# Attention in twelve steps instead of eight, with six tiles' router inside the attention loop, on 8 cores

**Profile.** How to read it: one execution, slowest core, us unless ns; L and a number is a source line. 1 busy time by engine, 2 the same in 40 slices (tenths; PEclk the granted TensorE clock), 3 DMA queues, 4 the chain that set the end, 5 groups by cost and what they waited for, 6 DMA issues and landing times.

```text
span 225.3 us, 4192 instructions; the slowest of 8 cores (221.2 to 225.3 us)
## 1 busy us (share of the span) xinstructions
PE 188.2 (84%) x1509; PEld 93.9 (42%) x1509; DVE 166.0 (74%) x327; ACT 129.8 (58%) x317; POOL 86.2 (38%) x198
## 2 busy tenths in 40 slices
PE   7676677897988898898989799998799989977880
PEld 7534333433324334234232343344255467864530
DVE  3879987868998998999996235457988993443366
ACT  5147006544866877787898898567329945502140
POOL 7779457415735414724602404590301212001100
PEclk9999975579999999999999999999999999999996
DMA  5018793400000000000000000000000000000000
GB/s 130 15 34 210 170 187 122 110 0 4 3 3 2 0 3 2 3 0 4 2 1 3 2 3 1 0 3 1 0 0 0 0 3 0 0 1 3 0 0 23
DMA packets 8340, 5.91 MB, mean 26 GB/s; under 512 B 2488, under 2 KB 7744, under 8 KB 8320
## 3 DMA queue, kind: packets, MB, share of 16 engines
q1 hardware_dynamic: 6160, 3.74, 6.9%
q10 hardware_dynamic: 1488, 1.05, 1.9%
q0 software_dynamic: 672, 0.86, 1.5%
HBM read 2.27 MB, written 0.13 MB: 11 GB/s over the span
## 4 chain that ended last, share of the span: by engine, by line
PE 42%; DVE 33%; SPq 6%; ACT 5%; issue 5%; POOL 4%; DMA 4%; POOLq 0%; DVEq 0%; ACTq 0%
DVE NP L1299 15%; PE ps L954 9%; SPq L415 6%; PE ps L1032 5%; PE ps L934 5%; PE ps L907 4%; DVE arena L1470 3%; ACT E L733 3%; DVE NM L1299 2%; PE ps L1097 2%; PE ps L857 2%; DMA Qop<-MT 2%; DMA X<-x 2%; DVE st L1238 2%; PE ps L978 2%
## 5 line engine op out<-in xcount | busy, mean ns | idle before, releaser
L733 ACT ACTIVATE E<-ps 128x512 f32<-128x512 f32 (+2 forms) x160 | 80.2, 555 | 39.9 <-PE ps L934 38.5
L1299 DVE TENSOR_REDUCE NP<-ps 128x2 f32<-128x1024 f32 (+3 forms) x56 | 60.8, 1140 | 1.4 <-PE ps L907 0.7
L954 PE MATMUL ps<-E,Vu 128*32 128x512 f32 (+3 forms) x384 | 41.8, 514 | 0.4 <-POOL E L582 0.2
L907 PE MATMUL ps<-Kop,Qop 64*128 64x512 bf16 (+3 forms) x192 | 32.3, 352 | 5.4 <-DVE NP L1299 3.0
L934 PE MATMUL ps<-Qop,Kop 64*128 64x512 bf16 (+3 forms) x192 | 30.7, 344 | 6.4 <-ACT E L733 4.9
L582 POOL TENSOR_SCALAR_AFFINE_SELECT E<-E 128x512 f32<-128x512 f32 x32 | 20.4, 637 | 23.2 <-ACT E L733 23.1
L1299 DVE TENSOR_REDUCE NM<-ps 128x2 f32<-128x1024 f32 (+3 forms) x24 | 24.1, 1044 | 5.1 <-PE ps L914 4.6
L814 ACT ACTIVATE arena<-ps,WG 128x128 f32<-128x128 f32 x72 | 19.8, 384 | 6.3 <-PE ps L1032 3.3
L978 PE MATMUL ps<-Kop,identb 128*128 128x512 bf16 x65 | 18.3, 387 | 4.3 <-DVE NM L1299 2.8
L934 PEld LDWEIGHTS ps<-Qop,Kop 64*128 64x128 bf16 x192 | 8.5, 95 | 30.5 <-ACT E L733 26.4
L509 POOL TENSOR_SCALAR ve<-mv 128x2 f32<-128x2 f32 (+1 forms) x10 | 1.9, 194 | 50.2 <-DVE mv L1241 50.0
(11 more groups left out here) (170 smaller groups left out, 260.6 us busy)
## 6 DMA issues: line engine op xcount, KB each, us to landing
Kop<-arena SPq DMA_DIRECT2D x12, 96.0 KB, 3.4
Qop<-arena POOLq DMA_DIRECT2D x6, 96.0 KB, 3.2
Qop<-arena ACTq DMA_DIRECT2D x6, 96.0 KB, 3.5
ew<-f_ew SPq DMA_DIRECT2D x1, 512.0 KB, 4.5
w<-b_w SPq DMA_DIRECT2D x2, 256.0 KB, 3.7
Kop<-arena SPq DMA_DIRECT2D x12, 32.0 KB, 2.8
X<-x SPq DMA_DIRECT2D x1, 256.0 KB, 4.5
X<-x ACTq DMA_DIRECT2D x1, 256.0 KB, 4.9
```

The costliest lines, as they stand in the source:

```text
L733: act.activation(dst, src.rearrange("p (x q) -> p x q", x=len(heads)), ACT.Exp, scale=SCORE_SCALE).then_inc(s_exp, 1)
L907: last = pe.matmul(ps[:, first + h, j * width:(j + 1) * width], Qop[r, i // GT, PAIR * pair + x, i % GT * P:(i % GT + 1) * P], Kop[r, k0 / ...
L954: last = pe.matmul(ps[col:col + 32, PV_BANK, W5 - width:W5], Vu[:, PAIR * STEPS[s][0] + x, kt, :], E[:, row % ESLOTS, 2 * x + h, W5 - widt ...
L1299: dve.tensor_reduce(to[:, :, heads[0]:heads[-1] + 1, i % GT], ps[:, first:first + 2, 0:len(heads) * (k1 - k0)].rearrange("p h (x w) -> p h ...
```

**Old kernel.**

| | us |
|---|---|
| time, median of 3 runs | 227.1 |
| time of the profiled execution | 227.03 |
| span of the slowest core (core 1), profiled | 225.3 |
| PE busy | 188.2 (84%) |
| DVE busy | 166.0 (74%) |
| ACT busy | 129.8 (58%) |
| POOL busy | 86.2 (38%) |

**Task.**

```python
def attn_a(x, ...):                     # differential attention, 8 heads of two maps, head size 8
    scores = einsum('bhqd,bhkd->bhqk', q, k)
    attn = softmax(scores + causal)     # S = 1024
    w = attn[:, :, 0] - lam * attn[:, :, 1]
    o = einsum('bhqk,bhkd->bhqd', w, v)
    o = o * rsqrt(mean(o * o) + EPS) * (1 - LAMBDA_INIT)
    return o @ Wo.T
def attn_b(batch, ...):                 # linear attention, 2 heads of 64, 128 features, then a ReLU layer 128-512-128
    z = proj - 0.5 * sum(x * x); z = z - max(z); phi = exp(z) / sqrt(m) + FEAT_EPS
    S_kv = running sum of k v; out = num / den, Wo, layer norm, FFN
def ffn(x, router_w, router_b, expert_w, expert_b):   # 8 experts, top one
    probs = softmax(x @ router_w + router_b)
    out_all = einsum('th,ehd->ted', x, expert_w) + expert_b
    return max(probs) * out_all[argmax(probs)]
x = x + attn_a(ln(x), ...)
x = x + ffn(ln(x), ...)
x = x + attn_b(ln(x), ...)
x = x + ffn(ln(x), ...)
```

**Modification.** The attention goes in twelve steps: tiles 0 to 3, then 4 and 5, then 6 and 7, each for all four pairs of heads, with a new ISSUE. A step of two tiles has value products and exponential rows of at most 256 columns (two heads share one item). Its maxima are placed by two DMAs instead of one. The projection, norm and router inside the loop are those of tiles 0 to 5; behind it only those of tiles 6 and 7 are left. The weights of the later layers are loaded after the fourth and fifth placing of maxima instead of the first and second. Behind the loop the tables of positions go, and each engine has a written order. The filler matmuls of that stage go; those of the later stages stay. The sum over experts is three adds that halve instead of a reduction; of tile 7, and of the first of the two tiles in the second mixture layer, VectorE scales and adds the experts straight from PSUM. The scaled store of the values goes from VectorE to ScalarE.

```diff
 ISSUE = (
-    "AAAAAAAATAAAA",
-    "BABAABBTABABAA",
-    "BAPAPABAPPABAHBTTABAPBA",
-    "BAPBAPBAPABABAPABA",
-    "BPABAPABHBPTABAPBAA",
-    "BPBABAABPABHPBAABPABPABAPABHBTBAABPBAA",
-    "BPBAABPBAABPPABAPBAPABHBAABPBTABABPBAA",
-    "BPABPBAABPABAPBABAPBAABPBPBTDBBPB",
-    "BHBPBPBPPBWBPBPBNPBHBXBPBRBCPBPPPH")
-
-
-DD_AT, WO_AT, X_AT, ROUTER_AT = 3, 3, 4, 4
-COPY_AT, COPYX_AT, GATE_AT = 2, 4, 4
-SCALE_D, RES_D, NORM_AT, GATE_D = 1, 2, 3, 4
-
-
-T_P, KV_P = (9, 12, 16, 18), (10, 14, 17, 20)
-PR_P, ST_P = (12, 17, 18, 21, 21), (20, 21, 21, 20, 22, 22)
-COPY_A, SCALE_A, EXP_A = (9, 12, 16, 19), (10, 14, 16, 20), (13, 17, 20, 21, 21)
-STATS_D, NORM_D = (4, 9, 13, 16), (6, 9, 14, 17)
-VA_D, RM_D = (9, 12, 16, 18), (11, 16, 18, 20, 21)
-LAST_POS = 24
-
-WEIGH_D = 0
...
-STEPS = [(pair, half) for half in (1, 0) for pair in range(NPAIR)]
+BLOCKS = ((0, 4), (4, 6), (6, 8))
+STEPS = [(pair, t0, t1) for t0, t1 in BLOCKS for pair in range(NPAIR)]
 LAST = len(STEPS) - 1
-STEP_TILES = {0: range(GT, TB), 1: range(GT)}
+GROUP0_LAST = LAST - NPAIR
...
+for s, (_, t0, t1) in enumerate(STEPS):
+    for i in reversed(range(t0, t1)):
+        if i >= GT:
             GROUPS += [(s, i, heads, 0, W5) for heads in at_once(W5)]
-        k0 = W5 if half == 0 else 0
+        k0 = W5 if i >= GT else 0
         GROUPS += [(s, i, heads, k0, P * (i + 1)) for heads in at_once(P * (i + 1) - k0)]
...
-    keys = STEP_TILES[half][-1] + 1
-    for kt in range(keys):
-        width = min(W5, P * (keys - kt))
+for s, (_, t0, t1) in enumerate(STEPS):
+    for kt in range(t1):
+        width = P * min(t1 - t0, t1 - kt)
...
-        MOE = [(NG, GT, 0, (0, 4), (1, 5), WEIGH_D), (1, OWN, OWN0, (6,), (5,), EH)]
-
-
-        LA_A, LA_B = (6, 4, 6, 4, 6), (7, 5, 7, 5, 7)
+        MOE = [TOKENS, TOKENS[1:]]
+
+
+        LA_A, LA_B = (6, 6, 6, 4, 6), (7, 7, 7, 5, 7)
...
-                pair, half = STEPS[s]
+                pair, c0, c1 = STEPS[s][0], *columns(s)
                 sp.wait_ge(s_ring, RING_AT["T", s] + 1)
-                sp.dma_start(Qop[MROWS, 1 - half, PAIR * pair:PAIR * (pair + 1), :].rearrange("k w (t q) -> k (w t) q", t=GT),
-                             MT[:, s, :]).then_inc(s_m[s], 16)
+                if c1 - c0 == W5:
+                    sp.dma_start(Qop[MROWS, half_of(s), PAIR * pair:PAIR * (pair + 1), :].rearrange(
+                        "k w (t q) -> k (w t) q", q=P), MT[:, s, :]).then_inc(s_m[s], 16)
+                else:
+                    rows = 2 * PARTS * tiles_in(s)
+                    for w in range(PAIR):
+                        sp.dma_start(Qop[MROWS, half_of(s), PAIR * pair + w, c0:c1].rearrange("k (t q) -> k t q", q=P),
+                                     MT[w * rows:(w + 1) * rows, s, :]).then_inc(s_m[s], 16)
...
                 place_maxima(s)
-                if s == 0:
+                if s == 3:
                     later_weights()
-                if s == 1:
+                if s == 4:
                     last_weights()
...
+            def store_values(p):
+
+                act.wait_ge(la["v"], p + 1)
+                if p == 0:
+                    act.wait_ge(la["vz"], 1)
+                for k in range(2):
+                    t = 2 * p + k
+                    last = act.activation(VA[:, t, :, 0:LD],
+                                          ps[:, LA_A[p], WO + k * P:WO + (k + 1) * P].rearrange("p (h d) -> p h d", h=LH),
+                                          ACT.Copy, scale=before[:, t:t + 1])
+                last.then_inc(la["ve"], 1)
+
+            def weigh(k, n, halves=range(2)):
+
+                g, j = place(k, n)
                 f = ffn[k]
-                ng, gt, t0, xbanks, lbanks, de = MOE[k]
-
-                def weigh(n):
-
-                    g, j = n // gt, n % gt
-                    act.wait_ge(f["w"], g + 1)
-                    if n >= RING:
-                        act.wait_ge(f["sum"], n - RING + 1)
-                    for e in range(de, NE):
-                        if e % EH == 0:
-                            act.wait_ge(f["e"], 2 * n + e // EH + 1)
-                        b = 2 * (n % RING) + e // EH
-                        last = act.activation(EO[:, n % RING, e, :], ps[:, b, e % EH * D:(e % EH + 1) * D], ACT.Copy,
-                                              scale=WG[:, g, j, e:e + 1])
-                        if e % EH == EH - 1:
-                            last.then_inc(f["m"], 1)
-
-                if k:
-                    copy_x(k, 0)
-                    gate_exp(k, 0)
-                for n in range(ng * gt):
-                    if ng > 1 and n == COPY_AT:
-                        copy_heads(1)
-                    if ng > 1 and n == COPYX_AT:
-                        copy_x(k, 1)
-                    if ng > 1 and n == GATE_AT:
-                        gate_exp(k, 1)
-                    if k == 0:
-                        pairs_act(2 * n)
-                    if k == 0:
-                        pairs_act(2 * n + 1)
-                    weigh(n)
-                if k == 0:
-                    for at in range(2 * TB, LAST_POS):
-                        pairs_act(at)
-
-            ffn_act(0)
+                act.wait_ge(f["w"], g + 1)
+                if k == 0 and n >= RING:
+                    act.wait_ge(f["sum"], n - RING + 1)
+                for b in halves:
+                    act.wait_ge(f["e"], 2 * n + b + 1)
+                    for e in range(b * EH, (b + 1) * EH):
+                        last = act.activation(EO[:, n % RING, e, :], ps[:, 2 * (n % RING) + b, e % EH * D:(e % EH + 1) * D],
+                                              ACT.Copy, scale=WG[:, g, j, e:e + 1])
+                    last.then_inc(f["m"], 1)
+
+            weigh(0, 0)
+            weigh(0, 1)
+            weigh(0, 2)
+            copy_heads()
+            weigh(0, 3)
+            copy_pair(0)
+            weigh(0, 4, range(1))
+            scale_pair(0)
+            weigh(0, 4, range(1, 2))
+            store_values(0)
+            copy_x(0)
+            weigh(0, 5)
+            exp_pair(0)
+            copy_pair(1)
+            gate_exp(0, 1)
+            scale_pair(1)
+            store_values(1)
+            weigh(0, 6)
+            exp_pair(1)
+            copy_pair(2)
+            scale_pair(2)
+            store_values(2)
+            copy_pair(3)
+            exp_pair(2)
+            scale_pair(3)
+            store_values(3)
+            exp_pair(3)
+            exp_pair(PAIRS)
...
             pe.wait_ge(s_om, 32)
-            ffn_pe(0)
+            pe.wait_ge(s_exp, 2 * len(ITEMS))
+            head_products(LAST, LAST_BANK)
+            experts(0, 0, range(1, 2))
+            biases(0, 1)
+            experts(0, 1)
+            biases(0, 2)
+            experts(0, 2)
+            transpose_heads(1, LAST, HT_BANK)
+            biases(0, 3)
+            experts(0, 3)
+            biases(0, 4)
+            project_heads(1, WO_BANK)
+            experts(0, 4, range(1))
+            transpose_pair(0)
+            experts(0, 4, range(1, 2))
+            project_pair(0)
+            biases(0, 5)
+            norm_products(0)
+            head_x(0, 1, X_BANK[0])
+            experts(0, 5, range(1))
+            feature_products(0)
+            experts(0, 5, range(1, 2))
+            biases(0, 6)
+            head_router(0, 1, ROUTER_BANK)
+            experts(0, 6, range(1))
+            transpose_pair(1)
+            experts(0, 6, range(1, 2))
+            project_pair(1)
+            biases(0, 7)
+            norm_products(1)
+            feature_products(1)
+            experts(0, 7)
+            transpose_pair(2)
+            project_pair(2)
+            state_products(0)
+            state_products(1)
+            norm_products(2)
+            feature_products(2)
+            transpose_pair(3)
+            state_products(2)
+            project_pair(3)
+            state_products(3)
+            norm_products(3)
+            feature_products(3)
+            norm_products(PAIRS)
+            feature_products(PAIRS)
+            state_products(4)
+            state_products(5)
...
+            biases(1, 0)
+            biases(1, 1)
+            keep_busy(6, BUSY_OWN)
+            head_x(1, 0, X_BANK[1])
+            keep_busy(4, BUSY_OWN_X)
+            head_router(1, 0, ROUTER_BANK)
+            experts(1, 0)
+            experts(1, 1)
...
-                xg = X[:, g * GT:(g + 1) * GT, :].rearrange("p a b -> p (a b)")
-                dve.tensor_tensor(xg, ps[:, bank, :], xg, ALU.add).then_inc(done, 1)
+                tiles = TOKENS[g]
+                xg = X[:, tiles[0]:tiles[-1] + 1, :].rearrange("p a b -> p (a b)")
+                dve.tensor_tensor(xg, both(bank)[:, 0:len(tiles) * P], xg, ALU.add).then_inc(done, 1)
...
             def normalise_first():
-                norm_ffn(0, 0, tiles_of(0))
+                norm_ffn(0, 0, TOKENS[0])
                 fence(dve.tensor_scalar(PK, X[:, 0:OWN, :], own[:, 0:1], None, ALU.mult))
```

(146 more changed lines are left out.)

323 lines of the change are left out of this document (109 added, 214 removed).

**After the run.** The kernel now needs 3.7% less time.

The changed kernel takes 220.12 us (median of 4 runs, 218.16 to 220.29) against 227.17 us before (median of 4); the ratio is 0.9629, 95% interval [0.9587, 0.9671]. Ratios here leave out the runs in a slower state of the chip, in which the cores of a die show a lower clock, so they are not the quotients of the medians. The kernel is faster, and by more than was forecast (221.9). The slowest core's span in the profiled execution is 218.3 us (core 6), before 225.3.

The account below looks back on a forecast made before the run. The prediction took VectorE to bound the loop up to its last maximum and TensorE from there. It summed 227.1 + 4 (loop) - 7 (behind it) - 2 (end) = 222, put at 221.9 us, between 216 and 228.

Parts of the forecast that it names:

- the loop 4 us longer: Attention loop: added TensorE and VectorE work, partly absorbed by some 9 us of TensorE idle time, ends it only 4 us later.
- the stretch behind it 7 us shorter: Behind the loop, 148 to 190 us: 7 us off, leaving 35 of 42 us, TensorE's own work there.
- the end 2 us shorter: Very end: eight short steps and one sum replace two halves weighed and two sums, 2 us off.
- The loop, step one: In the loop: two 256-wide value rows replace one 512-wide, about 1.2 us more per head pair, 5 us in all.
- The loop, step two: In the loop: four more VectorE rounds at 0.8 us, 3 us; two more early router tiles, about 2 us on either engine.
- the stall of the second router: Behind the loop: six tiles are weighed at once, without the stall of about 7 us.
- mostly in idle time: Behind the loop: 53 filler matmuls at 379 ns, about two thirds in this stage, go; they stood mostly in idle time.
- The other side: Whole kernel: loop takes full 10 us, ScalarE's value stores eat gain; about 229 us, or 233; slower has chance 0.12.

**Why the prediction was right in its result and wrong in two of its three terms.**

The forecast was 221.9 us in a range from 216 to 228, and faster by over 2% as the likeliest case; the change took 220.12 us, 7.05 less than before. It was the sum of three terms: the loop 4 us longer, the stretch behind it 7 us shorter, the end 2 us shorter. The medians over the cores gave -1.4, -3.7 and -1.5. Two of the three missed, by 5.4 and 3.3 us in opposite directions, so that the number came out close is in good part luck: the forecast had the gain wholly behind the loop.

**The main cause.** The largest single part is the cut of the attention loop into twelve steps: with its new order of the loop, but with four tiles' router and everything behind it as before, it took the time to 223.15 us (ratio 0.9788 [0.9734, 0.9842], where the whole change has 0.9629), and the loop from 122.0 to 117.8 us. With the three halving adds put to it and nothing else, the kernel took 220.97 us, against 220.12 for the whole change. So the six tiles' router, the written order behind the loop, the moved value store, the experts mixed on VectorE and the dropped fillers together add less than 1 us by these medians (the intervals of the ratios overlap): the changed kernel's loop gives back 2 to 3 us for the router of two more tiles, and its stretch behind the loop is 3 us shorter in the median than with the twelve steps and the adds alone (46.6 against 49.7 us).

**The loop, step one: value products of half the width cost 5 us more. Wrong.** The term took the busy time of a shape, divided by its count, as the price of a row (1.07 us for 512 columns, 0.64 for 256). Cutting the rows in two in the kernel before left it at 227.95 us (ratio 0.9983, interval [0.9938, 1.0028]), with 41.3 us of TensorE in 576 matmuls against 41.8 in 384. The quotient is no price because it counts each row to the end of its last matmul (390 ns long by its mean), and TensorE has begun the next work by then. In the changed kernel the quotient of a 256-wide row is still 0.62 us, but the busy times of the value products' four shapes add up to 44.2 us and all of them together are busy for 42.3. At the end of that kernel's loop six such rows, the last of them half as wide, take 2.51 us from their first start to the next work, where the quotients would have 3.6.

**The loop, step two: VectorE's extra rounds cost 3 us, two more tiles' router 2 us. Right in size.** Up to the last maximum VectorE was busy for 90.48 us before and 93.48 with the twelve steps alone (core 1); that part of the loop took 98.1 us and 102.2, 4.1 more. The router of six tiles instead of four cost the loop 2.4 us.

**The loop, the step that was not there.** A step's items (the scores computed again, and their exponentials) wait for all its maxima. The order string puts 20 items behind the last maximum before, 14 of them the last step's own, and 13 in the new one, 8 of them the last step's. That part of the loop, in which VectorE is mostly idle (8.89 us busy of 23.90 before), fell from 23.9 us to 15.6 with the twelve steps alone and to 17.5 in the changed kernel with its longer router. TensorE's work moved with it: 22.15 us in that part became 14.17, and 85.16 us ahead of the last maximum became 92.55. The forecast looked at what the steps add, and let the end of the loop stand; that is the 8 us that turned +4 into -4 for the twelve steps. Six of the seven items fewer are the last step's own, which no order can put ahead of its maxima, and one is the order's; eight steps in a better order were not run.

**Behind the loop: the stall of the second router is worth 7 us. Wrong in size.** ScalarE did work 6.94 us from 160 to 170 us where it had worked 2.93. But that idle time was only partly on the path. With the router of six tiles put in and the old order, reductions and value store kept, the stretch took 49.3 us on the cores that kept a clock of 1.00 against 50.3, 51.8 in the median, and the kernel 227.73 us. In the changed kernel it took 44.7 us on the cores that kept theirs. So at full clock the stretch gained 5.6 us, of which the router of six tiles, with its second part further back and without 18 fillers, gave 1.0. The adds gave about 1.5: with the reduction back, the point behind the last of these sums came 1.6 us later, at a clock of 1.00 on both cores compared, and the whole stretch was 1.2 us longer at a like clock of 0.93. The other 3 us or so go with the written order, the value store on ScalarE, the tile mixed on VectorE and the other dropped fillers, which were not run alone. With twelve steps but four tiles' router, the same adds gave 0.6 us. There the chain of waits goes through the experts' matmuls (23% of it) and little through the sum (7% in the kernel before); with the rest of the change and the reduction back, the reduction was 15% of the chain. A sum by one reduction took 1.81 to 1.83 us in that chain, and by three adds 1.32 to 1.50, where the forecast had 1.9 and 1.1. The Trainium skill's page "VectorE: DVE Perf Modes", section "Rules for kernel authors", says of a reduction on the hot path that it is the slowest operation of this engine and that one should consider restructuring; this case agrees in that the restructured sum is the faster one.

**Fillers "mostly in idle time": true in the main, and yet they were needed.** In the kernel before they took 6% of the chain of waits behind the loop, about 3 us. The forecast let the filler matmuls of this stage go without a price for the clock. Without them TensorE pauses behind the last experts. On core 6 it was busy 1.92 and 1.35 us of two windows of 3 us, and the granted clock was 0.50 (1.2 of 2.4 GHz) for the 6 us that followed. Five of the eight cores took 46.6 to 47.9 us for the stretch behind the loop, the other three 44.7. Ten filler matmuls in the pauses brought all eight to 44.7. The price is 1.9 us in the median; in the time of the whole kernel (219.27 against 220.12 us) it is not clear of the scatter. The Trainium skill's page "TensorE: Matmul & The Clock Gate", section "What's actually happening", describes this as a gate that activity opens and idleness closes, with two rates; the windows here show those two.

**The end: 2 us. Right, a little large.** 30.4 us became 28.9. With the reduction back it was 29.3, so 0.4 come from the adds. The other 1.1 us go with weighing one of two tiles in VectorE's eight short steps while ScalarE weighs the other, which was not run alone.

**The other side.** The way to a slower kernel named a loop that pays all of the added work and value stores on ScalarE that eat the gain. The loop did not pay; what came near was six tiles' router without the new order behind the loop, at 227.73 us.

**What to carry to other kernels.**

In a pipeline where a step's second half waits for the whole of its first, look at what stands behind the last instruction of the engine that bounds it: shorter steps make the part up to there a little longer (4.1 us here) and cut the rest (8.3 us here). An idle engine in a window is no gain until the chain of waits goes through it; the same cheaper operation was worth 0.6 us with TensorE on the chain and about 1.5 us once VectorE was on it. When filler matmuls are taken out with the stall they covered, read the granted clock on every core, not on the slowest only, and compare stages of two kernels only at a like clock: best core against best core would have put those 1.5 us at 3.2.

**What the runs showed of the hardware.**

- A reduction of 1024 fp32 elements takes 1.90 us where it reads every 128th element of a row in SBUF, and 1.22 us where it reads scores in order from PSUM. It was not tried whether the stride or the memory makes the difference.
- Value matmuls of four column groups cost by their columns: 384 of up to 512 columns took 41.8 us, 576 for the same products (384 of 256, 128 of 128 and 64 of 512 columns) took 41.3 us.
- After the same kind of pause the clock halved on some cores of an execution and not on others (core 0 of the changed kernel: 1.06 us busy of 3 from 170 to 173, and the clock stayed at 1.00). With the reduction put back all eight cores had a stretch at half clock behind the loop.
